# Quantised network, first pass: rows turned two pairs ahead, and the order of work in a pair changed on VectorE, GpSimd, TensorE and ScalarE

## The edit

Four orders are changed; every instruction keeps its shape and its operands.

- TensorE: two pairs are turned ahead of the first slot, and in slot p pair p+2 is turned after block 5 (before: pair p+1, after block 2).
- VectorE: in slot p the clip of pair p+1 comes first, then product 0, the maximum of pair p-1, and products 2, 3, 5.
- ScalarE: pair p+1 is made bf16 after block 1 (before: after block 4).
- GpSimd: pair p+2 is divided and rounded at the head of the slot, and the two products follow (before: divide, product 1, round, product 4).

```diff
@@ GpSimd
             def slot(p):
                 if ahead(p, 2):
                     divide(p.shift(2))
+                    round_rows(p.shift(2))
                 product(p, ON_POOL[0])
-                if ahead(p, 2):
-                    round_rows(p.shift(2))
                 product(p, ON_POOL[1])
@@ VectorE
             def slot(p):
+                if ahead(p, 1):
+                    clip(p.shift(1))
                 product(p, 0)
-                product(p, 2)
                 if not p.first:
                     absmax(p.shift(-1))
+                product(p, 2)
                 product(p, 3)
-                if ahead(p, 1):
-                    clip(p.shift(1))
                 product(p, 5)
@@ TensorE
             turn(Pair(0))
+            turn(Pair(1))
...
             def slot(p):
                 for m in range(M):
                     gate_up(p, m)
-                    if m == 2 and ahead(p, 1):
-                        turn(p.shift(1))
+                if ahead(p, 2):
+                    turn(p.shift(2))
@@ ScalarE
                     if m in ON_POOL:
                         up_copy(p, m)
-                    if m == 4 and ahead(p, 1):
+                    if m == 1 and ahead(p, 1):
                         unround_rows(p.shift(1))
```

## The program it belongs to

```python
def act_fake_quant(x, clip_factor):
    scale = sigmoid(clip_factor) * max(abs(x)) / QMAX        # one scale for the whole tensor
    return clip(round(x / scale), -QMAX - 1.0, QMAX) * scale
xq = act_fake_quant(x, clip_x)
gate = einsum('bsh,ih->bsi', xq, weight_fake_quant(w_gate))  # 704 columns
up = einsum('bsh,ih->bsi', xq, weight_fake_quant(w_up))
h = act_fake_quant(silu(gate) * up, clip_down)               # again one scale over all samples
out = einsum('bsi,hi->bsh', h, weight_fake_quant(w_down))
```

## The kernel as it stood

| what | value |
|---|---|
| time, median of 3 runs | 1519.54 us (1519.28 to 1519.69) |
| the profiled execution's own time / its span | 1526.43 us / 1523.1 us |
| TensorE busy in the span | 1393.5 us (91%) |
| VectorE / ScalarE / GpSimd busy | 1048.6 us (69%) / 991.0 us (65%) / 474.1 us (31%) |
| mean granted TensorE clock | 0.937 of full speed |

### Profiler output for the unedited kernel

One profiled execution on the slowest core, in us unless ns is written; L12 is line 12 of the kernel. 1 busy time (PEld: TensorE's weight loads), 2 busy tenths in 40 slices (PEclk: granted clock), 3 DMA queues, 4 the chain that ended last, 5 costly groups with the idle time before them and its releaser, 6 DMA issues. The chain is left out here.

```text
span 1523.1 us, 40569 instructions
## 1 busy us (share of the span) xinstructions
PE 1393.5 (91%) x14490; PEld 1191.2 (78%) x14490; DVE 1048.6 (69%) x2357; ACT 991.0 (65%) x3470; POOL 474.1 (31%) x534
## 2 busy tenths in 40 slices
PE   6599999998689999999988999999999999856768
PEld 5488888886589999999987888888888888745545
DVE  2488888885677877777755677677677676545576
ACT  2399999997356454445455767677777677735554
POOL 4155555444212121212201232222222222335435
PEclk9799999998799999999998999999999999977765
DMA  8111111000100000000000000000000000000002
GB/s 228 41 38 35 36 36 36 28 28 1 75 15 8 14 14 7 14 7 14 7 2 1 2 1 0 0 0 0 0 0 0 0 0 0 2 1 0 0 28 71
DMA packets 17853, 29.93 MB, mean 20 GB/s; under 512 B 3816, under 2 KB 8648, under 8 KB 17672
## 3 DMA queue, kind: packets, MB, share of 16 engines
q1 hardware_dynamic: 16264, 26.72, 5.9%
q0 software_dynamic: 1536, 2.53, 0.6%
HBM read 24.27 MB, written 3.74 MB: 18 GB/s over the span
## 5 line engine op out<-in xcount | busy, mean ns | idle before, releaser
L1199 ACT ACTIVATE f_silu<-f_psD 128x228 f32<-128x228 f32 x256 | 92.3, 361 | 175.9 <-PE f_psD L277 174.6
L787 POOL TENSOR_TENSOR a_E<-a_E,a_rinv 114x912 f32<-114x912 f32 x64 | 109.4, 1710 | 285.3 <-DVE a_rinv L840 285.3
L826 DVE TENSOR_REDUCE a_rmax<-a_psS 114x8 f32<-114x912 f32 x128 | 141.5, 1106 | 74.2 <-PE a_psS L519 71.4
L714 ACT ACTIVATE a_E<-a_E,a_exp_scale 114x114 f32<-114x114 f32 x512 | 191.6, 383 | 0.7 <-DVE a_E L832 0.7
L860 DVE TENSOR_TENSOR a_qkT_low<-a_psM,a_qkT_high 128x456 f16<-128x456 f32 (+1 forms) x192 | 118.7, 625 | 62.8 <-ACT a_qkT_high L680 53.2
L1329 DVE TENSOR_TENSOR f_hid<-f_silu,f_psW 128x228 f32<-128x228 f32 x256 | 99.7, 389 | 85.0 <-ACT f_silu L1199 68.0
L787 POOL TENSOR_TENSOR f_x<-f_x,a_rinv 114x912 f32<-114x912 f32 x64 | 108.7, 1709 | 118.5 <-DVE a_rinv L840 118.5
L714 ACT ACTIVATE f_x<-f_x 114x114 f32<-114x114 f32 x512 | 144.1, 289 | 0.0
L275 PE MATMUL f_psU<-f_late_high,f_hid_high 128*114 128x256 bf16 x512 | 142.2, 278 | 1.0 <-DVE H L1349 0.2
L275 PE MATMUL a_psM<-a_xT_high,a_late_high 128*128 128x228 f16 x512 | 136.8, 267 | 3.6 <-DVE a_xT_low L860 3.6
L277 PE MATMUL f_psU<-f_late_high,f_hid_low 128*114 128x256 bf16 x512 | 139.8, 273 | 0.0
(11 more groups left out here) (255 smaller groups left out, 4305.6 us busy)
## 6 DMA issues: line engine op xcount, KB each, us to landing
a_next_piece<-f_late_dram SPq DMA_DIRECT2D x16, 256.0 KB, 2.7
a_after_piece<-a_late_dram SPq DMA_DIRECT2D x16, 256.0 KB, 2.9
f_next_piece<-a_late_dram SPq DMA_DIRECT2D x16, 256.0 KB, 2.6
out_dram<-H SPq DMA_DIRECT2D x32, 114.0 KB
f_x<-patches_dram SPq DMA_DIRECT2D x9, 384.0 KB, 10.5
H<-tok_rows SPq DMA_DIRECT2D x36, 32.0 KB, 4.0
raw_a_qk<-a_qk_dram SPq DMA_DIRECT2D x1, 1024.0 KB, 13.5
tok_W<-tok_W_dram SPq DMA_DIRECT2D x1, 768.0 KB, 4.5
```

The source lines that it names most:

```text
L714: m = act.activation(E[d][0:S, n, :], E[d][0:S, n, :], ACT.Exp, scale=scale, accum_out=rsum[d][0:S, n:n + 1])
L787: pool.tensor_tensor(E[d][0:S], E[d][0:S], rinv[d][0:S, :].unsqueeze(2).to_broadcast([S, 8, S]), ALU.mult).then_inc(scaled, 1)
L826: dve.tensor_reduce(rmax[d % 2][0:S, :], psS[0:S, :, 0:S], AX.X, ALU.max).then_inc(max_done, 1)
L1199: act.activation(act_s[j % 2][:].rearrange("p s k -> p (s k)"), psD[j % 2][:, 0:PAIR], ACT.Silu).then_inc(silu_done, 1)
```

## A guess before measuring

The prediction took a chain through all engines to set the 6.77 us pair, with TensorE's 4.1 us as the floor after. At 4.6 us a pair, 32.5 us saved less about 1 us gave 31.5 us: 1488 us, from 1479 to 1500.

## On the chip

New time over old: 0.9747, so faster.

The kernel takes 1483.38 us (median of 4 runs, 1482.71 to 1484.24) where the kernel before took 1519.62 us beside it: 36.2 us less, a ratio of 0.9747 with a 95% interval of 0.973 to 0.9765. The prediction's 1488 us (1479 to 1500) held. The profiled execution before took 1526.43 us, some 7 us more than its median, so the profiles differ by more than the times do. Its mean granted clock was 0.937; of the 13 runs of this kernel beside the experiments, those within 1 us of their median of 1520.93 us show 0.942 or 0.943.

A forecast was written before the change was run, and what follows sets the result against it.

The forecast's parts named there:

- The pair is set by a chain through all engines, and the idle 2.2 us at 15 hand-overs go: First pass: turn, clip behind maximum and product 3, columns, TensorE again set the 6.77 us pair; 2.2 us idling goes.
- Rows are turned a slot earlier, so the clip finds them ready: First pass: the earlier turn lets VectorE's clip start at once, with bf16 columns ready before TensorE finishes the pair.
- The clock gives back up to 0.9 us a pair: Blocks 0 to 2, 2.46 us after idling against 1.57 us for blocks 3 to 5, could lose up to 0.9 us.
- TensorE's floor is 4.1 us, and I take 4.6 us a pair: First pass after the change: TensorE's 1.57 + 1.57 + 0.97 us bounds a pair; in-order waits and loop overhead make 4.6.
- 15 x 2.17 us: First pass: the saving over 15 hand-overs between pairs, 32.5 us less in all.
- The second turn costs about 1 us at the start: Ahead of the first slot, the second turn must wait for GpSimd's rows and gives back about 1 us.
- The way to the other side: Silu of block 1 waiting for GpSimd's divide and round: a 6.8 us loop, kernel at 1523 us; slower had chance 0.03.

## Afterwards

### Why the prediction was right

**The main cause.** Nearly all of the 36.2 us come from VectorE's and ScalarE's new orders. Before, the clip of the next pair (VectorE's step that limits the turned rows), though its rows were turned long before, stood on VectorE behind product 2, the 1.58 us maximum and product 3; ScalarE made the bf16 columns after it, and TensorE could not start the next pair without these. With the two orders changed and nothing else, the kernel took 1486.64 us beside 1520.93 us (ratio 0.9767, 0.9741 to 0.9793): 34.3 us less, where the whole change gave 36.2. How much of it is VectorE's order and how much ScalarE's was not tried; moving VectorE's maximum alone behind the last product gave 21.7 us (1499.25 us, ratio 0.985). A pair fell from 6.44 us on average (5.96 at full clock, 6.77 at a mean granted clock of 0.75) to 3.67 us.

**"The pair is set by a chain through all engines, and the idle 2.2 us at 15 hand-overs go": right.** In the trace after, TensorE waits for the bf16 columns in no pair of the loop; in one pair of it the columns are ready 1.5 us before they are used. But the chain does not run through all engines: in the kernel before, neither the turn nor GpSimd was a link that held it up. It went from the first blocks through ScalarE's silu of block 2 to product 2 (2.28 us at full clock), and from there over the maximum, product 3, the clip and the columns to the next pair (3.68 us).

**"Rows are turned a slot earlier, so the clip finds them ready": wrong as a reason.** The clip had found its rows ready before, too: in the kernel before at full clock they were turned 2.8 us ahead of the clip. With the early turn and GpSimd's new order alone, the kernel took 1526.89 us beside 1520.93 us (ratio 1.0029, 1.0014 to 1.0045). The early turn helps only once the clip stands first: then the turn is a link of a 3.90 us loop (turn, clip, product 0, maximum, product 2, block 2 of the next pair, turn), and turning two ahead takes the pair to 3.67 us. With TensorE's order alone put back the first pass took 74.0 us against 71.8 for the whole change; the kernels took 1485.76 and 1483.38 us, and the intervals of their ratios overlap.

**"The clock gives back up to 0.9 us a pair": right in kind.** Twelve matmuls took 2.46 us after the idle time and 1.35 us in pairs at full clock, which is 1.2 against 2.4 GHz by the granted clock of two such stretches of the kernel before (windows view; the column after the five engines' busy times):

```profile
1389.30:1391.10 1.80, 1.80 (x11) 1.44 (x10) 0.81 (x2) 0.72 (x3) 0.00 (x0) 0.50 0.00 0
1364.60:1365.60 1.00, 1.00 (x12) 0.98 (x12) 0.45 (x1) 0.61 (x3) 0.58 (x1) 1.00 0.02 8
```

After the change 24 matmuls take 2.65 us, and over four pairs the granted clock is 1.00. The gap did not even have to go for that: with the maximum alone moved TensorE still idled 1.70 us a pair, and the clock was 1.00. In a slow pair the half clock costs 6.77 - 5.96 = 0.8 us. What the clock gave of the 36.2 us can be estimated: if every pair before had taken the 5.96 us of full clock, the orders would give 15 x (5.96 - 3.67) = 34.4 us, and 32.9 us after the 1.5 us that the start costs (below). That leaves about 3 us for the clock. The Trainium skill, "TensorE: Matmul & The Clock Gate", section "HAM oscillation — how this bites in real kernels", describes bursts of matmuls that start at half clock again and again because each follows a wait. The trace agrees in part: in the slow pairs the wait is on ScalarE's columns (2.0 to 2.2 us) in place of the DMA wait told there, but after a longer wait of 2.92 us one pair started at full clock (the last section has its line), so the wait alone does not decide it.

**"TensorE's floor is 4.1 us, and I take 4.6 us a pair": too high.** This is the term that was mis-sized. The forecast took TensorE's work in a pair as 1.57 us for each half of the blocks and 0.97 us for the transposes. The 0.97 us were read from a stretch at half clock; at full clock the transposes take 0.61 us, and the two halves of the blocks take 2.65 us together, not 3.14. So TensorE's work is about 3.2 us, and VectorE (3.56 us a pair), ScalarE (3.47) and GpSimd (3.35) are the fuller engines. The 0.5 us that the forecast added to its floor for in-order waits is too much as well: the pair came out 0.1 us above VectorE's busy time. That VectorE's work is now the floor is read from these busy times; no run tested it.

**"15 x 2.17 us": the base was too high as well, and the two errors partly cancelled.** The forecast's saving per pair is 6.77 - 4.6 = 2.17 us. The 6.77 us were read from one slow pair; over 15 pairs the mean was 6.44 us in a profiled execution that itself took 7 us more than the median. The measured saving is 15 x (6.44 - 3.67) = 41.6 us in the profiles, less the start, which is 40 us in the first pass; and 36.2 us between the medians. By the medians that is (36.2 + 1.5) / 15 = 2.5 us a pair, and so a pair of about 6.2 us before, by estimate: the forecast's pair after was 0.9 us too long and its pair before about 0.6 us. That 1488 lies within 5 us of the measured time is in part luck.

**"The second turn costs about 1 us at the start": right, a little low.** The second pair's turn ahead of the first slot waits for GpSimd's rows. From the end of VectorE's first rounding to the first block it was 1358.55 - 1356.04 = 2.5 us before and 1358.38 - 1354.33 = 4.05 us after: 1.5 us.

**The way to the other side (a loop through GpSimd and ScalarE): it exists, but elsewhere.** The forecast feared a loop of 6.8 us because the divide and the round now stand ahead of the products; the pair took 3.67 us. With GpSimd's rounding left behind the product of block 1, as before, and all else changed, such a loop formed: turn, blocks 0 and 1, the copy of `up`, product 1 (0.67 us), round (1.04 us), turn, about 4.2 us, with TensorE idling 1.05 us for the rows in each pair; 1490.98 us, ratio 0.9796 (0.9769 to 0.9823). So in this kernel putting the divide and the round first does not create the loop, it opens it: the rows of two pairs ahead then stand behind no product of the current pair.

### What to carry to other kernels

When every engine idles a third of the time or more in a steady loop, write down for the engine that waits what its release stood behind on the releaser's own queue, not only which engine released it: here the input was ready 2.8 us before the instruction that used it, and moving that instruction forward was worth more than making the input earlier still. Put what another engine needs for its next round first in an in-order queue, and work that nobody waits for (a running maximum) behind it. When a producer is moved further ahead, check that what it waits for does not depend on the current round; one instruction on GpSimd in the wrong place cost some 7 us here (a first pass of 79.0 us in place of 71.8, with GpSimd's order alone put back).

### What the hardware showed that was not expected

The same loop ran at two speeds within one execution of the kernel before: pairs of 5.96 us at granted clock 1.00 and pairs of 6.77 us at 0.75, between which TensorE idled 2.0 to 2.2 us. Lines of its timeline and of the windows view:

```profile
1370.47 1.35 PE L1622 MATMUL f_ps<-f_xqT,f_guT 128*128 128x228 bf16 x12 [2.92 <-ACT f_xqT L1657]
...
1382.39 2.46 PE L1622 MATMUL f_ps<-f_xqT,f_guT 128*128 128x228 bf16 x12 [2.92 <-ACT f_xqT L1657]
...
1399.02 0.46 DVE L1558 SCALAR_TENSOR_TENSOR f_a<-f_ps,f_gsc,f_sg 128x228 f32 x1 [1.07 <-ACT f_sg L1644]
...
1370.47:1376.42 5.95, 4.40 (x28) 3.30 (x29) 3.74 (x6) 3.79 (x10) 2.99 (x4) 0.71 0.00 0
```

After the same wait of 2.92 us one pair started at full clock and another at half clock. What half clock costs depends on where it falls. In the slow pair that starts at 1395.93, product 2 starts 1399.02 - 1395.93 = 3.09 us after the pair does, where at full clock it was 2.28; from there to the next pair, at 1402.70, it is 3.68 us, as at full clock: that part is VectorE's and ScalarE's. So a slow pair is 0.8 us longer, although its matmuls and transposes are busy 1.5 us longer (4.56 against 3.04 us). And the pair from 1370.47 on, whose blocks 0 to 2 ran at full clock and whose later blocks did not, took 5.95 us at a mean granted clock of 0.71: there the lower clock cost the pair nothing.

With 1.7 us of idling (the maximum moved alone) the pairs from the second on all ran at 1.00. The kernel before scattered from run to run: its 13 runs beside the experiments took 1518.36 to 1526.75 us with mean granted clocks of 0.946 to 0.936, while those of the changed kernel stayed within 1482.71 and 1484.24 us. That the number of slow pairs differed in these runs would fit, but only one of them was traced.
